# Cross-attention and LSTM block on one core: T centred by a mean, inputs by partition halves, two layer norms on ScalarE

### Which function is being tuned?

```python
# W, b: attention;  wf uf bf, wi ui bi, wc uc bc: gates;  wo uo bo: head
def attention(p, ctx):
    att = softmax(p @ (ctx @ W.T + b).T)          # 77 keys
    return relu((att @ ctx) @ W.T + b)
def ffn(h):                                       # scan over the 2 steps
    c = in_c
    for t in range(2):
        f = sigmoid(h[t] @ wf.T + c @ uf.T + bf)
        i = sigmoid(h[t] @ wi.T + c @ ui.T + bi)
        g = tanh(h[t] @ wc.T + c @ uc.T + bc)
        c = f * c + i * g
    return tanh(h @ wo.T + c @ uo.T + bo)
x = x + attention(layernorm(x), ctx)
x = x + ffn(layernorm(x))
```

### Which lines change?

T was centred by taking the row mean from the weights and multiplying a second time with the centred weights (`w_centered`, `tc_transposed`, `bias_centered`). Now two products with the weights' row means give the mean of T over its features for each key (`keys_mean`, added to `bias_mean` in one bank), ScalarE copies it, and `tc_copy` forms T + b - mean on VectorE. Slabs 0 and 1 were loaded as rows on one queue and transposed rows on the other (slab 0), or one half of the tiles on each (slab 1); now each queue brings 64 partitions with all of them. The second layer norms of slabs 0 and 1 are written by ScalarE as x * rstd + shift, with a small VectorE operation for the shift; those of slabs 2 and 3 stay on VectorE. The call lists of all engines are reordered. Lines of the lists that are not shown (later than slab 1) change in order only, with the same calls.

```diff
-                sp.dma_start(XX[:, 0, h, 0], xx[:, 0, h, 0]).then_inc(l_x[0, h], 16)
+                sp.dma_start(XX[0:HALF, 0, h], xx[0:HALF, 0, h]).then_inc(l_x[0, h], 16)
             sp.dma_start(U[:, 0, 0:GATES], uT[:, 0, 0:GATES]).then_inc(l_u[0], 16)
-            sp.dma_start(XX[:, 1, 0], xx[:, 1, 0]).then_inc(l_x[1, 0], 16)
+            sp.dma_start(XX[0:HALF, 1], xx[0:HALF, 1]).then_inc(l_x[1, 0], 16)
...
-                act.dma_start(XX[:, 0, h, 1], xx[:, 0, h, 1]).then_inc(l_xT[f"0_{h}"], 16)
+                act.dma_start(XX[HALF:, 0, h], xx[HALF:, 0, h]).then_inc(l_x[0, h], 16)
             act.dma_start(U[:, 1, 0:GATES], uT[:, 1, 0:GATES]).then_inc(l_u[1], 16)
-            act.dma_start(XX[:, 1, 1], xx[:, 1, 1]).then_inc(l_x[1, 1], 16)
+            act.dma_start(XX[HALF:, 1], xx[HALF:, 1]).then_inc(l_x[1, 0], 16)
...
+            def layernorm(s, h):
+
+                if s >= 2:
+                    act.wait_ge(s_hT, upto(s - 2, 1))
+                act.wait_ge(s_shift, upto(s, h))
+                for j in (2 * h, 2 * h + 1):
+                    nc.scalar.activation(H[:, s % 2, j], x_row(s, j), ACT.Identity, bias=shift2[:, s, j:j + 1],
+                                         scale=rstd2[:, s, j:j + 1]).then_inc(s_h, 1)
...
-            def tc_copy(oc):
-
-                act.wait_ge(s_tcps, oc + 1)
-                act.wait_ge(s_bc, 1)
-                nc.scalar.add(Tc_T[:, oc], p_tc[oc][:, 0:STEPS * KEYS], b_c[:, oc:oc + 1]).then_inc(s_tc, 1)
+            def t_mean():
+
+                act.wait_ge(s_tmps, 1)
+                nc.scalar.copy(T_mean[:], p_tmean[:, 0:STEPS * KEYS]).then_inc(s_tmean, 1)
 
             def t_copy(oc):
 
-                act.wait_ge(s_tps, KC)
+                act.wait_ge(s_tc, oc + 1)
...
+            t_mean()
+            t_copy(0)
             t_copy(1)
-            t_copy(0)
-            tc_copy(1)
+            exponentials(0, 0)
             t_rows_copy()
-            u_hi(0)
-            exponentials(0, 0)
+            exponentials(0, 1)
+            probs_T_copy(0, 0, 2)
             t_hi()
-            probs_T_copy(0, 0, 2)
-            exponentials(0, 1)
             w_hi(0)
             w_hi(1)
             probs_T_copy(0, 2, TILES)
             exponentials(1, 0)
             exponentials(1, 1)
+            layernorm(0, 0)
+            u_hi(0)
             h_hi(0, 0)
-            w_head_hi()
+            layernorm(0, 1)
+            probs_T_copy(1)
             h_hi(0, 1)
-            probs_T_copy(1)
             probs_hi_again(1)
+            exponentials(2, 0)
             gate_tanh(0, 0, 0)
+            exponentials(2, 1)
             gate_tanh(0, 0, 1)
             gate_tanh(0, 0, 2)
-            exponentials(2, 0)
-            exponentials(2, 1)
-            gate_tanh(0, 0, 3)
+            layernorm(1, 0)
+            layernorm(1, 1)
+            u_hi(1)
...
+            def shift(s, h):
+
+                tiles = slice(2 * h, 2 * h + 2)
+                dve.wait_ge(s_rstd2, TILES * s + 2 * h + 2)
+                nc.vector.scalar_tensor_tensor(shift2[:, s, tiles], mv2[:, s, tiles, 0], -1.0, rstd2[:, s, tiles],
+                                               ALU.mult, ALU.mult).then_inc(s_shift, 1)
...
-            def w_centered(k):
-
-                dve.wait_ge(s_wmean, k + 1)
-                nc.vector.tensor_scalar(W_c[:, k], CW[:, k, 0:D], w_mean[:, k, 0:1], None,
-                                        ALU.subtract).then_inc(s_wc, 1)
-
-            def bias_centered():
-
-                dve.wait_ge(s_bmean, 1)
-                nc.vector.tensor_tensor(b_c[:], vec[:, V_ATTN:V_ATTN + KC], p_bmean[:, 0:1].to_broadcast([P, KC]),
-                                        ALU.subtract).then_inc(s_bc, 1)
-
             def tc_copy(oc):
 
-                dve.wait_ge(s_tcps, oc + 1)
-                dve.wait_ge(s_bc, 1)
-                nc.vector.tensor_scalar(Tc_T[:, oc], p_tc[oc][:, 0:STEPS * KEYS], b_c[:, oc:oc + 1], None,
-                                        ALU.add).then_inc(s_tc, 1)
+                dve.wait_ge(s_tps, oc + 1)
+                dve.wait_ge(s_tmean, 1)
+                nc.vector.scalar_tensor_tensor(Tc_T[:, oc], p_t[oc][:, 0:STEPS * KEYS], vec[:, V_ATTN + oc:V_ATTN + oc + 1],
+                                               T_mean[:], ALU.add, ALU.subtract).then_inc(s_tc, 1)
...
-            w_centered(0)
-            w_centered(1)
-            bias_centered()
             stats1(0, 0)
             tc_copy(0)
+            tc_copy(1)
             stats1(0, 1)
             score_max(0, 0, 2)
             max_scaled(0, 0, 2)
             score_max(0, 2, TILES)
+            max_scaled(0, 2, TILES)
             reciprocal(0, 0, 2)
-            max_scaled(0, 2, TILES)
             normalise(0, 0, 2)
+            bias_later()
             stats1(1, 0)
             stats1(1, 1)
-            t_lo()
             reciprocal(0, 2, TILES)
             normalise(0, 2, TILES)
             score_max(1)
+            residual(0, 0)
             max_scaled(1)
-            residual(0, 0)
             stats2(0, 0)
+            stats1(2, 0)
             residual(0, 1)
             reciprocal(1)
+            shift(0, 0)
             stats2(0, 1)
+            normalise(1)
             normalise_again(1)
-            layernorm(0, 0)
-            layernorm(0, 1)
-            normalise(1)
-            layernorm(0, 2)
-            layernorm(0, 3)
+            stats1(2, 1)
+            shift(0, 1)
             bias_first()
             h_lo(0, 0)
+            t_lo()
             score_max(2)
+            probs_lo(1)
             h_lo(0, 1)
-            probs_lo(1)
-            stats1(2, 0)
-            stats1(2, 1)
+            stats1(3, 0)
+            max_scaled(2)
             residual(1, 0)
+            stats2(1, 0)
             residual(1, 1)
-            stats2(1, 0)
             stats2(1, 1)
-            max_scaled(2)
+            shift(1, 0)
             state_keep(0, 0, 0)
-            layernorm(1, 0)
-            layernorm(1, 1)
+            shift(1, 1)
             state_add(0, 0, 0)
-            layernorm(1, 2)
-            layernorm(1, 3)
+            score_max(3)
             reciprocal(2)
+            normalise(2)
             normalise_again(2)
-            normalise(2)
-            state_keep(0, 0, 1)
+            state_sum(0, 0, 0)
             h_lo(1, 0)
             h_lo(1, 1)
...
+                n = STEPS * KEYS
                 for oc in range(KC):
-                    last = mm(p_bmean[:, 0:WIDE], mean_w[:], vec[:, V_ATTN + oc:V_ATTN + oc + 1].to_broadcast([P, WIDE]),
-                              start=(oc == 0), stop=(oc == KC - 1))
-                last.then_inc(s_bmean, 1)
-
-            def tc_transposed(k):
-
-                pe.wait_ge(s_wc, k + 1)
-                t_transposed(W_c, k, p_tc, s_tcps)
+                    mm(p_tmean[:, 0:n], mean_w[:], vec[:, V_ATTN + oc:V_ATTN + oc + 1].to_broadcast([P, n]),
+                       start=(oc == 0), stop=False)
+
+            def keys_mean(k):
+
+                pe.wait_ge(l_cw[k], 16)
+                pe.wait_ge(s_wmean, k + 1)
+                last = mm(p_tmean[:, 0:STEPS * KEYS], w_mean[:, k, 0:1].to_broadcast([P, P]), CW[:, k, D:],
+                          start=False, stop=(k == KC - 1))
+                if k == KC - 1:
+                    last.then_inc(s_tmps, 1)
 
             def t_rows():
 
@@ -1232,154 +1233,154 @@
                         last = nc.tensor.transpose(p_rows[:, t * D + oc * P:t * D + (oc + 1) * P], T_T[:, oc, t], ident[:])
                 last.then_inc(s_trows, 1)
 
-            keep_warm(35, p_ring[0])
+            keep_warm(28, p_ring[0])
+            bias_mean()
             t_transposed(CW, 0, p_t, s_tps)
-            keep_warm(1, p_ring[0])
-            bias_mean()
+            keys_mean(0)
+            keys_mean(1)
             t_transposed(CW, 1, p_t, s_tps)
-            tc_transposed(0)
-            tc_transposed(1)
-            fill(3, p_rows, s_bc, 1)
+            keep_warm(8, p_ring[0])
+            fill(2, p_rows)
+            scores(0, 0, 2)
+            fill(1, p_rows)
+            scores(0, 2, TILES)
             t_rows()
-            scores(0, 0, 2)
-            fill(2, p_uc0, s_bc, 1)
-            scores(0, 2, TILES)
             u_c0(0, 0)
-            fill(1, p_rows, s_trc, 1)
             u_c0(0, 1)
-            u_c0(0, 2)
             probs_turn(0, 0, 2)
+            fill(1, p_rows, s_trc)
             scores(1)
             attend(0, 0)
+            fill(1, p_rows, s_trc)
             probs_turn(0, 2, TILES)
+            u_c0(0, 2)
             u_c0(1, 0)
             attend(0, 1)
             u_c0(1, 1)
-            fill(1, p_rows, s_trc, 1)
+            fill(3, p_rows, s_trc)
+            scores(2)
+            h_turn(0, 0)
             u_c0(1, 2)
-            scores(2)
-            fill(1, p_rows, s_trc, 1)
-            h_turn(0, 0)
             probs_turn(1)
-            h_turn(0, 1)
             gate_h(0, 0, 0, 0)
```

(272 more changed lines are left out.)

### What does the profiler show before the change?

One profiled execution on the slowest core, in us unless ns is written; L12 is line 12 of the kernel. 1 busy time (PEld: TensorE's weight loads), 2 busy tenths in 40 slices (PEclk: granted clock), 3 DMA queues, 4 the chain that ended last, 5 costly groups with the idle time before them and its releaser, 6 DMA issues.

```text
span 103.6 us, 1890 instructions
## 1 busy us (share of the span) xinstructions
PE 97.7 (94%) x620; PEld 86.4 (83%) x620; DVE 74.6 (72%) x194; ACT 49.8 (48%) x107; POOL 33.6 (32%) x60
## 2 busy tenths in 40 slices
PE   6999999989999999999999999999999999999930
PEld 6999896979997789887888888999988888899920
DVE  0455598999999989996841899999923014798980
ACT  0516997336288970177316932643204163721630
POOL 5005329539881069670600007005000040000540
PEclk9999999999999999999999999999999999999997
DMA  2999999900000000000000000000200002400066
GB/s 33 276 366 427 403 399 387 331 32 0 9 0 3 0 0 0 0 0 6 0 0 0 0 0 0 3 0 6 101 0 0 0 0 82 171 6 28 23 206 199
DMA packets 5465, 9.06 MB, mean 87 GB/s; under 512 B 464, under 2 KB 3408, under 8 KB 5456
## 3 DMA queue, kind: packets, MB, share of 16 engines
q1 hardware_dynamic: 4448, 6.77, 18.3%
q10 hardware_dynamic: 1008, 2.18, 5.9%
HBM read 6.85 MB, written 2.10 MB: 86 GB/s over the span
## 4 chain that ended last, share of the span: by engine, by line
PE 71%; DMA 10%; DVE 9%; SPq 2%; POOL 2%; issue 1%; ACT 1%; DVEq 0%; POOLq 0%; ACTq 0%
PE p_ring L1068 33%; PE p_ring L1120 11%; DMA XX<-xx 10%; PE p_ring L1147 9%; PE p_ring L1129 5%; PE p_slab L1046 4%; PE p_scores L993 2%; PE p_slab L1035 1%; PE p_slab L1036 1%; DVE X L782 1%; DVE st L679 1%; PE p_slab L1171 1%; PE p_scores L1171 1%; DVE st L617 1%; PE p_probsT L1011 1%
## 5 line engine op out<-in xcount | busy, mean ns | idle before, releaser
L457 ACT ACTIVATE gate<-p_ring,bias 128x512 f32<-128x512 f32 x24 | 16.4, 691 | 27.7 <-PE p_ring L1129 21.0
L1068 PE MATMUL p_ring<-HT_hi,W_lo 128*128 128x512 f32 (+1 forms) x56 | 15.7, 364 | 0.0
L1068 PE MATMUL p_ring<-HT_hi,W_hi 128*128 128x512 f32 (+1 forms) x56 | 15.7, 369 | 0.0
L1068 PE MATMUL p_ring<-HT_lo,W_hi 128*128 128x512 f32 (+1 forms) x56 | 14.8, 363 | 0.0
L1068 PEld LDWEIGHTS p_ring<-HT_hi,W_lo 128*128 128x128 f32 x56 | 9.8, 188 | 1.7
L1068 PEld LDWEIGHTS p_ring<-HT_lo,W_hi 128*128 128x128 f32 x56 | 9.6, 188 | 1.4
L1068 PEld LDWEIGHTS p_ring<-HT_hi,W_hi 128*128 128x128 f32 x56 | 9.1, 189 | 1.3 <-issue 0.2
L717 DVE SCALAR_TENSOR_TENSOR add<-gate 128x512 f32<-128x512 f32 x8 | 5.5, 687 | 5.4 <-ACT gate L457 5.4
L340 POOL TENSOR_TENSOR U_lo<-U,U_hi 128x256 fp32r<-128x256 f32 x8 | 6.2, 803 | 9.4 <-ACT U_hi L487 6.2
L737 DVE SCALAR_TENSOR_TENSOR C_lo<-C,C_hi 128x512 fp32r<-128x512 f32 x8 | 5.4, 683 | 4.2 <-ACT C_hi L466 4.2
L360 POOL TENSOR_TENSOR XX<-head,XX 128x512 f32<-128x512 f32 x2 | 2.6, 1296 | 17.8 <-ACT head L472 17.8
(11 more groups left out here) (146 smaller groups left out, 228.1 us busy)
## 6 DMA issues: line engine op xcount, KB each, us to landing
X<-x SPq DMA_DIRECT2D x2, 512.0 KB, 10.2
XX<-xT SPq DMA_DIRECT2D x2, 512.0 KB, 6.9
out<-XX SPq DMA_DIRECT2D x3, 256.0 KB, 2.2
out<-X SPq DMA_DIRECT2D x3, 256.0 KB, 2.2
XX<-xx ACTq DMA_DIRECT2D x2, 256.0 KB, 6.4
XX<-xx SPq DMA_DIRECT2D x2, 256.0 KB, 6.1
XX<-xx SPq DMA_DIRECT2D x1, 512.0 KB, 10.3
XX<-xx ACTq DMA_DIRECT2D x1, 512.0 KB, 10.4
```

The costliest lines, as they stand in the source:

```text
L457: nc.scalar.activation(gate[:, q, oc], p_ring[n % RING][:], ACT.Tanh, bias=bias[:, c:c + 1], scale=1.0 if q == 2 else 0.5).then_inc(s_act, 1)
L1068: last = mm(bank[:, half(h)], w[:, k, q, oc * P:(oc + 1) * P], ht[:, STEPS * g + t, k, half(h)], start=(start and k == 0), stop=(stop and ...
```

### How long did it take before?

| | |
|---|---|
| median of 3 runs | 104.99 us (104.83 to 105.17) |
| the profiled execution | 105.29 us, span 103.6 us |
| TensorE busy (matmul) | 97.7 us, 94% of the span |
| VectorE busy | 74.6 us, 72% |
| ScalarE busy | 49.8 us, 48% |
| GpSimd busy | 33.6 us, 32% |
| HBM read / written | 6.85 MB / 2.10 MB |
| granted TensorE clock | 0.994 of full speed |

### Faster or slower?

New time over old: 1.117, so slower.

The changed kernel took 117.63 us (median of 4 runs, 116.29 to 118.33) against 104.91 us before; the ratio is 1.117, 95% interval 1.107 to 1.127. The profiled execution took 116.29 us, its span was 114.6 us (103.6 before), and the mean granted clock of TensorE was 0.889.

The account below looks back on a forecast made before the run. TensorE, never idle from 23.35 to 96.00 us, was taken to bound the kernel. An earlier first turn (-0.75 us) and a wait between gate products (+0.2 us) summed to -0.55 us: 104.4 us, range 103.3 to 105.5.

Parts of the forecast that it names:

- The queues carry the same bytes: Loads of slabs 0 and 1: bytes per queue unchanged, so VectorE still waits for slab 1's rows at 12.96 us.
- the stretch that it looked at: TensorE from 23.35 to 96.00 us, claimed to have not one idle moment at full clock.
- The early stage: Work before slab 0's normed rows reach TensorE: first turn near 20.9 instead of 21.65 us, 0.75 us gained.
- The residual ahead of the exponential's bias: Slab 0's residual starts near 16.1 instead of 17.34 us, pulling the statistics forward by about 0.75 us.
- the saving in the products for T: Dropping T's second products puts slab 0's scores perhaps half a microsecond forward, mostly lost again waiting for slab 1's rows.
- The wait of 0.2 us between the first gate products: TensorE may wait about 0.2 us there, the second half's norm standing behind both normalisations, slab 2's statistics and a shift.
- the sum: Whole kernel: -0.75 us from the earlier first turn, +0.2 us between gate products, giving -0.55 us.
- The forecast of -0.55 us in all: Whole kernel: net change of -0.55 us, to 104.4 us; faster by over 0.3% given chance 0.58.
- the change takes no product out of that stretch: TensorE, 23.35 to 96.00 us: no product removed, so the gain is only how much earlier slab 0's normed rows arrive.
- The strongest way to be slower: Reordered VectorE and ScalarE lists starve TensorE in the full stretch by over 1.1 us: about 105.6 us; slower, chance 0.23.

### Why was the prediction wrong?

The main cause: the loads of slabs 0 and 1, cut by partition halves, move fewer bytes per second, and the waits that this puts into TensorE's first 14 us drop its clock to 1.2 GHz for over 20 us. With the loads alone put back, the changed kernel took 105.16 us instead of 117.63 (1.0067 of the kernel before instead of 1.117). With the loads alone changed, the kernel before went from 104.66 to 115.45 us (1.098).

- **"The queues carry the same bytes"**, so slab 1 was to arrive at 12.96 us as before. This is the step that failed. The bytes are the same, the rate is not: 311 and 253 GB/s from 5 to 10 and 10 to 15 us, against 385 and 409, with the DMA engines fully busy in both kernels (shares of 0.99 to 1.05). VectorE could start on slab 0's first half 1.0 us later and on slab 1 3.1 us later. The number of partitions that a transfer reaches does it, not the length of the pieces (what one partition gets in one transfer): with 4 KB pieces over 128 partitions the transfers made 389 and 408 GB/s, with halves cut into the old lengths 297 and 265, in one run each. The Trainium skill ("SBUF — State Buffer", Door 1: The DMA port swizzle) says that a transfer's bandwidth depends on how many of the memory's ports its partitions reach; by that rule, 64 adjacent partitions reach half of them, and the loads should slow down. The trace agrees in direction. With two queues on the two halves at once the loss was not half but 19% and 38% in the two stretches.

- **The clock was taken as whole.** The prediction names full clock in the stretch that it looked at and never asked what keeps it there. In the changed kernel TensorE waited 2.33 us for its first scores (7.29 to 9.62 us), because VectorE's copies for them stand behind the statistics of the late slab 0. The clock fell about 1 us after this wait, and it stayed at 0.50 although the engine counts as busy for 4.81 to 5.00 of every 5.00 us; it came back near 34.5 us. In that time the scores of a slab took 3.70 us instead of 1.98, the attention product of half a slab 2.00 instead of 1.07, the transposes of a half 1.06 instead of 0.63. The order of the lists alone does not do this: with the loads put back the same wait was 1.13 us, and the clock of that profile stayed at 1.00. The Trainium skill ("TensorE: Matmul & The Clock Gate", HAM oscillation — how this bites in real kernels) describes products that wait for a DMA between bursts and fall back to the low clock; this trace agrees, with a fall from 1.00 to 0.50 behind the wait of 2.33 us.

- **How the loss divides.** The whole is 11.7%, about 12.3 us. With filler products in the two gaps, loads still by halves, the ratio was 1.037, about 3.9 us, at mean clocks of 0.994 and 0.990. So at least 8.4 us are the low clock, at most 3.9 us the late landing. At most, because the filler can hold the scores up: in a longer execution of that kernel (110.63 us, mean clock 0.973) it ran 2.3 us past slab 1's landing. The landing's own price was not isolated.

- **The early stage gained more than was said.** The forecast had slab 0's attention product end at 16.08 us as before, the residual at 16.1 us and the first turn of slab 0's normed rows at 20.9 us, 0.75 us earlier. With the loads put back the product ended at 15.69 us, the residual started at 15.73 and the turn at 20.66 us, 0.99 us earlier, and the first gate product at 22.05 instead of 23.10 us. The residual ahead of the exponential's bias worked as described; that the saving in the products for T would be mostly lost again did not hold. In the changed kernel all of it was swamped.

- **The wait of 0.2 us between the first gate products,** the only cost in the sum, did not come: with the loads put back TensorE was busy for 5.00 of 5.00 us from 20 to 25 us. It was idle for 0.15 us later, at 31.2 us, ahead of slab 1's first turn.

- **The gain did not reach the end.** The forecast of -0.55 us in all missed even with good loads: 1.0067 (1.0028 to 1.0106) of the kernel before, and 1.0018 (0.9984 to 1.0051) with more filler as well. In the profiled executions, the kernel with the loads put back needs 78.41 us from the first turn to the last product (20.66 to 99.07) and the kernel before 77.57 us (21.65 to 99.22): 0.84 us of the 0.99 us gained are given back. About 0.41 us is one product of the recurrent weights with the first state (21.12 to 21.53 us), the only call of TensorE's list that stood ahead of the turn and now stands behind it. About 0.15 us is the idle time just named. The last 0.28 us is not assigned. These two executions took 105.17 and 105.29 us, while the medians are 105.16 and 104.66 us; so more than this is lost between typical executions, and where the rest goes no trace shows. What is shown is that the step "the change takes no product out of that stretch" overlooked that it moves one into it. With TensorE full from there on, an earlier start buys nothing for work that only changed sides.

- **The strongest way to be slower** was given as gate products starved by over 1.1 us in all, for a time of 105.6 us. The idle time there is 0.15 us with the loads put back. The real way, slow loads and a fallen clock, was not named and cost about 12.3 us.

### What carries over to other kernels?

Load over all 128 partitions and divide a tensor between queues by columns or tiles (here 385 and 409 GB/s against 311 and 253 by halves); equal bytes are not equal time, and a busy share near 1 does not tell what rate it stands for, so read GB/s beside it. Where a kernel's start is a chain of small steps that TensorE waits for, late loads can cost far more than their delay (here 1.0 and 3.1 us late, and at least 8.4 us lost through the clock): before changing anything that feeds the first products, list TensorE's waits of the start and what fills them. An earlier start of a full engine counts only if the work behind the start line is the same work.

### What did the runs show of the hardware?

- Two transfers by partition halves, one on each queue at the same time, moved 253 to 311 GB/s in the stretches where whole ones moved 385 to 409, at busy shares of 0.99 to 1.05 in both; the recurrent weights are part of both figures. Loaded over all partitions but behind the halves, these weights came late too: TensorE waited 1.86 us for them in the kernel before with its loads by halves.
- A wait of 1.13 us among the first products left the clock at 1.00 in the profiled execution of the changed kernel with its loads put back; two of its ten executions had lower mean clocks, 0.975 and 0.978. In the changed kernel the clock fell about 1 us after the wait of 2.33 us; in the kernel before with its loads by halves, near 13.1 us, inside the wait of 1.86 us (11.84 to 13.70 us). In the changed kernel with each half load cut in two, a wait of 1.87 us left it whole and it fell near 15.8 us, inside the next wait of 2.04 us (14.69 to 16.73 us).
- The low clock outlasted its cause. After the 2.33 us wait it held for over 20 us, in which scores, transposes and small products kept the engine busy for 4.81 to 5.00 of every 5.00 us. In the changed kernel it came back 2 us into the gate products, but with each half load cut in two near 32.8 us, ahead of the first of them (32.98 us). In the execution of 110.63 us with filler in the gaps it fell near 14.4 us and came back near 17.8 us, while 22 filler products ran back to back. What brings it back is not isolated.
